# Three transformer blocks on one core: how the attention and MLP halves end

## Chip, cores and metric

The kernel runs on one core of one Trainium2 chip. The metric is the device time of one execution in microseconds (us); lower is better. The program is one launch; every stage follows the one before on the same core.

## What is computed

Four sequences of 512 tokens with 288 channels (`x`) and one conditioning vector per sequence (`cond`) go through a conditioned rotation and then three transformer blocks. Cut to what matters here:

```python
for l in (1, 2, 3):
    m = silu(cond) @ W_ada + b_ada                      # six rows per sequence
    y = layernorm(x) * (1 + scale) + shift
    q, k, v = split(y @ W_qkv + b_qkv)                  # 16 heads of 18
    o = softmax(q k^T / sqrt(18)) v
    x = x + gate_att * (o @ W_proj + b_proj)
    y = layernorm(x) * (1 + scale) + shift
    x = x + gate_mlp * mlp_l(y)                         # 288 -> 1152 -> 288, gelu
```

In block 2 `mlp_l` is a mixture of four experts, of which each token takes two; the kernel computes all four and weights them. Products are made exact enough by splitting each fp32 operand into a high and a low fp16 part ("parts" in the names); three products of parts stand for one.

## The kernel before

The program is a first stage (`prepare_and_rotate`, the modulation rows and the rotation) and then, for each block, `attention_half` and `mlp_half`: seven pieces one behind the other.
An attention half takes the four sequences (b = 0 to 3) in 16 units each (U = 0 to 15). A unit makes the transposed scores of four heads for 128 keys (`scores`, L1208), their exponentials on ScalarE (`exps`, L1075) and the averages of values (`weighted`, L1220, the unit before). Beside it stand pieces of other work, at fixed units: the maxima of coming scores (`scores_for_max` L1191, `take_max` L1306), the next sequence's q, k and v, and what is left of the sequence before, in four tiles of 128 tokens t:

- `by_token` (L1162): TensorE transposes the averages to rows of tokens, at U = 7, 9, 11, 13;
- `o_rows` (L1334, L1335): VectorE divides by the sums, which gathers the tile in SBUF;
- `tokens_split` with `split_o` (L882 to L888): GpSimd splits it into fp16 parts, four operations;
- `by_channel` (L1169): TensorE transposes the parts, at U = 8, 10, 12, 14; ScalarE copies them (`o_channels`, L1091);
- `proj_tile` (L1177): TensorE's projection, at U = 9, 11, 13, 15; `branch` (L1343): VectorE scales and adds the bias;
- `update` (L985, L987): GpSimd multiplies by the gate and adds to x.

For the last sequence no units are left, and the same four tiles follow as a tail: TensorE transposes tiles 0 and 1, then for each t channel tile t, projection t, token tile t + 2. There VectorE splits, and GpSimd makes the updates. The buffers are few: two PSUM slots of 1024 columns (`mx`, in the order of `max_ring`) hold in turn maxima, token tiles and projections, three slots of 512 (`st`, `score_ring`) hold scores and channel tiles; each waits until the user before has been read. In SBUF `on`, `o16` and `y` have two slots each.

In the last sequence's unit 11 VectorE also splits the first weight matrix of the MLP half (W1), whose fp32 form has been loaded into the staging buffer: `split_next_weights`, four operations (L1367 to L1371), behind its other work of that unit. Then SyncE loads W2 into the same buffer (L118) for the MLP half.

GpSimd issues some DMAs itself: the two that bring each row of maxima beside the stacked queries (`max_row`, L968), four times for each sequence, and 18 for the first sequence's queries (`stack_rows`, L788) in attention half 1 and at the end of MLP halves 1 and 2, where they serve the next attention half. The MLP half's stream on GpSimd is otherwise short: powers for the layer norm (L1615, L1617) and the low parts of the next q and k.

## Time and profile before

| | us |
|---|---|
| three runs | 1941.75, 1946.73, 1947.29 |
| median | 1946.73 |
| the profiled execution | 1948.81 |
| its span | 1947.1 |
| TensorE busy | 1673.3 (86%) |
| VectorE busy | 1185.4 (61%) |
| ScalarE busy | 1037.5 (53%) |
| GpSimd busy | 462.1 (24%) |
| granted TensorE clock, mean | 0.955 of full |

The profile describes one execution. Its span is the time from the first to the last recorded instruction; the execution's own time is 1.7 us more. The first stage ends at about 307 us, attention half 1 runs to about 630, MLP half 1 to 768, attention half 2 to 1062, MLP half 2 to 1522, attention half 3 to 1824, MLP half 3 to the end.

### The profile page before, as it was taken

How to read it: one execution, taken by the hardware profiler on the slowest of the kernel's cores; microseconds unless marked ns; L12 is line 12 of the kernel's file. 1: busy time of each engine (PE TensorE's matmuls, PEld its weight loads, DVE VectorE, ACT ScalarE, POOL GpSimd, SP SyncE). 2: the span in 40 equal slices, each digit the busy share in tenths (PEclk: the TensorE clock that was granted, in tenths of full speed). 3: DMA queues.
4: the chain of work that ended last, by engine and by line, in shares of the span. 5: the costliest groups of instructions: out<-in, count | busy, mean ns of one | idle time of the engine just before them, and what ended most of it. 6: DMA issues, size and time to landing. Idle time of an engine off the chain costs nothing. (4 is left out here: it accounts for less than half of the span.)

```text
span 1947.1 us, 28399 instructions
## 1 busy us (share of the span) xinstructions
PE 1673.3 (86%) x10090; PEld 807.3 (41%) x10090; DVE 1185.4 (61%) x2547; ACT 1037.5 (53%) x1950; POOL 462.1 (24%) x755
## 2 busy tenths in 40 slices
PE   7899976788876996888876999999999688887798
PEld 2335624223322663323323666666666222232465
DVE  4566634777773674677764774455544676675465
ACT  1311103576773663676774654555556477766454
POOL 1111133325433014325433000000003234353100
PEclk9999998799997998899998999999999799999799
DMA  5130002111101103011102101010101111010000
GB/s 149 34 76 1 1 1 79 44 27 31 38 1 31 50 1 86 21 26 29 38 1 57 60 1 61 1 61 3 33 1 34 52 38 33 18 26 29 1 16 35
DMA packets 43389, 64.49 MB, mean 33 GB/s; under 512 B 12920, under 2 KB 30976, under 8 KB 43250
## 3 DMA queue, kind: packets, MB, share of 16 engines
q1 hardware_dynamic: 38450, 59.82, 11.3%
q0 software_dynamic: 4800, 2.87, 0.6%
q8 instruction: 82, 1.34, 0.3%
q14 instruction: 57, 0.47, 0.1%
HBM read 38.76 MB, written 2.39 MB: 21 GB/s over the span
## 5 line engine op out<-in xcount | busy, mean ns | idle before, releaser
L1306 DVE TENSOR_REDUCE a_minus_max<-a_mx 128x2 f32<-128x1024 f32 x384 | 466.9, 1224 | 186.3 <-PE a_mx L1191 181.7
L1075 ACT ACTIVATE a_exp_scores<-a_st 128x512 f32<-128x512 f32 x768 | 417.2, 598 | 159.1 <-PE a_st L1208 147.3
L1878 DVE TENSOR_TENSOR m_hidden_parts<-m_hidden,m_hidden_parts 128x512 f16<-128x512 f32 x216 | 148.8, 690 | 304.3 <-ACT m_hidden L1691 304.1
L1691 ACT ACTIVATE m_hidden_parts<-m_hidden,mlp_b 128x512 f16<-128x512 f32 x216 | 148.3, 686 | 195.7 <-PE m_hidden L81 195.5
L81 PE MATMUL m_hidden<-h_mlp_parts,w_parts 128*128 128x512 f16 x864 | 216.0, 387 | 19.9 <-PEq L821 19.9
L1752 PE MATMUL m_out<-m_w_even,m_hidden_parts 128*128 128x288 f16 x1728 | 231.6, 286 | 0.0
L1208 PE MATMUL a_st<-q_stack,k_stack 55*128 55x512 f16 x768 | 153.6, 392 | 76.7 <-ACT a_exp_scores L1075 73.5
L1220 PE MATMUL a_av<-a_exp_scores,a_v_with_ones 128*32 128x512 f32 x1536 | 212.5, 628 | 2.5 <-ACT a_o_T L1082 2.5
L1191 PE MATMUL a_mx<-k_stack,q_stack 54*128 54x512 f16 x768 | 156.0, 401 | 53.6 <-DVE a_minus_max L1306 33.1
L1752 PEld LDWEIGHTS m_out<-m_w_even,m_hidden_parts 128*128 128x128 f16 x1728 | 168.7, 98 | 64.2
L1208 PEld LDWEIGHTS a_st<-q_stack,k_stack 55*128 55x128 f16 x768 | 41.9, 93 | 298.5 <-ACT a_exp_scores L1075 194.7
L1691 ACT ACTIVATE m_hidden<-m_hidden,mlp_b 128x512 f32<-128x512 f32 x216 | 147.0, 681 | 0.0
L1615 POOL TENSOR_TENSOR m_ln_rstd<-m_ln_var_eps,minus_half 128x4 f32<-128x4 f32 x11 | 12.3, 1120 | 539.7 <-DVE m_ln_var_eps L1800 539.7
L81 PEld LDWEIGHTS m_hidden<-h_mlp_parts,w_parts 128*128 128x128 f16 x864 | 85.3, 99 | 104.9 <-issue 28.3
L1752 PE MATMUL m_out<-m_w_odd,m_hidden_parts 128*128 128x288 f16 x864 | 115.2, 286 | 0.0
L354 ACT ACTIVATE squares_unused<-qr_rows 64x289 f32<-64x289 f32 (+31 forms) x64 | 26.7, 417 | 155.6 <-DVE qr_rows L554 155.6
L81 PE MATMUL m_hidden<-h_mlp_parts,m_w_odd 128*128 128x512 f16 x432 | 105.0, 379 | 0.0
L968 POOL DMA_DIRECT2D q_stack<-a_minus_max_T x96 | 50.6, 530 | 223.5 <-DVE a_minus_max_T L1315 223.2
L1752 PEld LDWEIGHTS m_out<-m_w_odd,m_hidden_parts 128*128 128x128 f16 x864 | 84.3, 98 | 32.4
L375 PE MATMUL bank<-qr_rows,identity 64*64 64x288 f32 (+42 forms) x128 | 69.8, 647 | 21.8 <-DVE qr_rows L554 17.5
L779 POOL TENSOR_TENSOR qk_parts<-h_or_qk,qk_parts 108x512 f16<-108x512 f32 (+1 forms) x55 | 63.7, 1159 | 103.7 <-ACT h_or_qk L1065 63.7
L311 POOL TENSOR_TENSOR norm<-norm,exponent_half 64x1 f32<-64x1 f32 x64 | 34.7, 543 | 205.8 <-ACT squares_unused L354 205.8
(286 smaller groups left out, 2466.3 us busy)
## 6 DMA issues: line engine op xcount, KB each, us to landing
k_stack<-qk_parts SPq DMA_DIRECT2D x252, 36.0 KB
raw_weights<-in_w SPq DMA_DIRECT2D x6, 1152.0 KB, 5.7
q_stack<-qk_parts SPq DMA_DIRECT2D x108, 54.0 KB
ada_weights<-in_ada_w SPq DMA_DIRECT2D x2, 1944.0 KB, 15.4
raw_weights<-in_w SPq DMA_DIRECT2D x3, 1296.0 KB, 6.2
m_w_raw<-in_w SPq DMA_DIRECT2D x3, 1296.0 KB, 6.5
raw_weights<-in_qkv_w SPq DMA_DIRECT2D x3, 864.0 KB, 5.3
raw_weights<-in_w SPq DMA_DIRECT2D x18, 144.0 KB, 6.2
```

The source lines that it names most:

```text
L81: mm = pe.matmul(out, part_of(lhs, c, l, lhs_cols), part_of(rhs, c, r, rhs_cols), start=(n == 0), stop=(n == len(PASSES) - 1))
L375: pe.matmul(bank[k % 2][0:D0, k:C], pick, AT[:, k:C], start=True, stop=True).then_inc(s_bc, 1)
L779: return eng.tensor_tensor(lo, src, hi, ALU.subtract)
L968: pool.dma_start(QS[64 * par + KS_ROWS:64 * par + KS_ROWS + 1, b % 2, 2 * g:2 * g + 2, :], MT[8 * par:8 * par + 8, k % 2, :]).then_inc(s_m ...
L1075: act.activation(E[:, U % 2, hd, :], st_slots[n % NST][:], ACT.Exp, scale=float(D) ** -0.5 / ROW_ONE).then_inc(s_str, 1)
L1191: mm = pe.matmul(to[:, par * 512:(par + 1) * 512], QS[at0:at0 + KS_ROWS, b % 2, p, t * 128:(t + 1) * 128], KS[at0:at0 + KS_ROWS, b % 2, p, ...
L1208: pe.matmul(to[par][:], KS[64 * par:64 * par + KS_ROWS + 1, b % 2, 2 * g + p, j * 128:(j + 1) * 128], QS[64 * par:64 * par + KS_ROWS + 1, ...
L1220: m = pe.matmul(av[32 * hd:32 * hd + 32, :], V[:, b % 2, j, 4 * g + hd, :], E[:, U % 2, hd, :], start=(j == 0), stop=(j == 3))
L1306: dve.tensor_reduce(MX[:, (4 * b + p // 2) % 2, :].rearrange("p (i j) -> p i j", i=2)[:, :, at0:at0 + 1].squeeze(2), mx_slots[MM[key] % 2] ...
L1691: a = act.activation(to, hb[f % 3][:], ACT.Gelu_apprx_tanh, bias=b1[:, n, f:f + 1], scale=1.0 / WS)
L1752: mm = pe.matmul(ob[t][:, 0:C], Hs[:, a, f % 3, t * 128:(t + 1) * 128], W2[n % 2][:, w, f, :], start=(f == 0 and q == 0), stop=(f == NF - ...
L1878: dve.tensor_tensor(Hs[:, 1, f % 3, :], g32[:, F % 2, :], Hs[:, 0, f % 3, :], ALU.subtract).then_inc(s_hs, 1)
```

## The change

In the attention half's tail the order is one list, `LAST_TILES`: token tiles 0, 1, 2, channel 0, token 3, projection 0, then channel and projection in turn; `max_ring` follows it. The splits are divided: VectorE makes those of tiles 0 and 2, GpSimd 1 and 3. The updates too: GpSimd 0 and 2, VectorE 1 and 3. Tiles 2 and 3 use a spare space in the exponentials' buffer (`E[:, 0]`, free once unit 14's averages are done) instead of the two slots of `on` and `o16`, so that they wait for no earlier tile; GpSimd clears the padding in it. There are separate semaphores for even and odd splits and for GpSimd's updates.

W1's split is six operations, a high and a low one for each of three chunks, at units 10 (two), 11, 12 (two) and 14 of the last sequence; SyncE's load of W2 waits for three low ones.

```diff
--- before.py
+++ after.py
@@ -244,7 +244,7 @@
         s_gr = sem("gate_rows_out")
-        block = ctx.enter_context(nc.Block())
+        block = ctx.enter_context(nc.Block(no_gpsimd_drain=True))
         NG = 4
@@ -685,6 +685,9 @@
 NST = 3
+WEIGHTS_AT = {10: ((0, False), (1, False)), 11: ((0, True),), 12: ((2, False), (1, True)), 14: ((2, True),)}
+LAST_TILES = ("tok", 0), ("tok", 1), ("tok", 2), ("chan", 0), ("tok", 3), ("proj", 0), ("chan", 1), ("proj", 1), ("chan", 2), \
+    ("proj", 2), ("chan", 3), ("proj", 3)
 XB = 5 * 128
@@ -724,12 +727,9 @@
                 yield "proj", b - 1, (U - 9) // 2
-    yield "tok", B - 1, 0
-    yield "tok", B - 1, 1
-    for t in range(NT):
-        yield "proj", B - 1, t
-        if t + 2 < NT:
-            yield "tok", B - 1, t + 2
+    for what, t in LAST_TILES:
+        if what != "chan":
+            yield what, B - 1, t
@@ -866,8 +866,8 @@
         s_yg, s_x, s_ones, s_pool = sem("branch_gated"), sem("x_updated"), sem("ones_beside_v"), sem("pool_order")
-        s_pad = sem("pad_cleared")
-        block = ctx.enter_context(nc.Block())
+        s_pad, s_on_last, s_x_last = sem("pad_cleared"), [sem("o_split_even"), sem("o_split_odd")], sem("x_updated_even")
+        block = ctx.enter_context(nc.Block(no_gpsimd_drain=True))
@@ -876,16 +876,26 @@
-        def split_o(eng, b, t, sem, n):
-
-            src, to = on[:, t % 2, :], o16[:, t % 2, :]
+        spare = E[:, 0, :, :].rearrange("p h q -> p (h q)")
+        on_spare = spare[:, 0:2 * C].rearrange("p (t c) -> p t c", t=2)
+        o16_spare = spare[:, 2 * C:2 * C + XB].bitcast(F16).rearrange("p (t c) -> p t c", t=2)
+
+        def on_of(b, t):
+            return on_spare[:, t - 2, :] if b == B - 1 and t >= 2 else on[:, t % 2, :]
+
+        def o16_of(b, t):
+            return o16_spare[:, t - 2, :] if b == B - 1 and t >= 2 else o16[:, t % 2, :]
+
+        def split_o(eng, b, t, sem, n, done):
+
+            src, to = on_of(b, t), o16_of(b, t)
             eng.tensor_copy(to[:, 0:C], src).then_inc(sem, 1)
             eng.wait_ge(sem, n + 4)
-            eng.sem_inc(s_on, 1)
+            eng.sem_inc(done, 1)
@@ -920,7 +930,7 @@
-            sp.wait_ge(s_w, 2)
+            sp.wait_ge(s_w, NK)
             load_w2(sp, io, T["staging"], T["mlp_of"][l][0], T["s_raw"])
@@ -971,11 +981,13 @@
                 pool.wait_ge(s_mmr, gathered(("tok", b, t)))
-                if t >= 2:
+                if b == B - 1 and t >= 2:
+                    pool.wait_ge(s_pad, 2)
+                elif t >= 2:
                     pool.wait_ge(s_st, ST["chan", b, t - 2] + 1)
                     pool.wait_ge(s_st, ST["chan", b - 1, t + 2] + 1)
-                split_o(pool, b, t, s_pool, done.n)
+                split_o(pool, b, t, s_pool, done.n, s_on if b < B - 1 else s_on_last[1])
                 done.pass_by(4)
@@ -983,8 +995,8 @@
                 pool.tensor_tensor(yt, yt, gbc[:, b, :], ALU.mult).then_inc(s_yg, 1)
-                pool.wait_ge(s_yg, NT * b + t + 1)
-                pool.tensor_tensor(xt, xt, yt, ALU.add).then_inc(s_x, 1)
+                pool.wait_ge(s_yg, NT * b + (t if b < B - 1 else t // 2) + 1)
+                pool.tensor_tensor(xt, xt, yt, ALU.add).then_inc(s_x if b < B - 1 else s_x_last, 1)
@@ -1024,11 +1036,16 @@
                         low(b + 2, 0)
-            for t in range(NT):
-                update(B - 1, t)
+            pool.wait_ge(s_av, 16 * B - 1)
+            pool.memset(o16_spare[:, :, C + 2 * CR:3 * 128], 0.0).then_inc(s_pad, 1)
+            tokens_split(B - 1, 1)
+            tokens_split(B - 1, 3)
+            update(B - 1, 0)
+            update(B - 1, 2)
             for i in range(2):
                 pool.wait_ge(s_md[i], 16 * 4 * B)
-            pool.wait_ge(s_x, NT * B)
+            pool.wait_ge(s_x, NT * (B - 1))
+            pool.wait_ge(s_x_last, 2)
@@ -1163,10 +1180,13 @@
             def by_channel(b, t):
-                pe.wait_ge(s_on, NT * b + t + 1)
-                to = score_slot(("chan", b, t))[:].bitcast(F16)
+                if b < B - 1:
+                    pe.wait_ge(s_on, NT * b + t + 1)
+                else:
+                    pe.wait_ge(s_on_last[t % 2], t // 2 + 1)
+                to, src = score_slot(("chan", b, t))[:].bitcast(F16), o16_of(b, t)
                 for k in range(5):
-                    tr = pe.transpose(to[:, k * 128:(k + 1) * 128], o16[:, t % 2, k * 128:(k + 1) * 128], ident16[:])
+                    tr = pe.transpose(to[:, k * 128:(k + 1) * 128], src[:, k * 128:(k + 1) * 128], ident16[:])
                 tr.then_inc(s_st, 1)
@@ -1268,13 +1288,8 @@
             weighted(B - 1, 15)
-            by_token(B - 1, 0)
-            by_token(B - 1, 1)
-            for t in range(NT):
-                by_channel(B - 1, t)
-                proj_tile(B - 1, t)
-                if t + 2 < NT:
-                    by_token(B - 1, t + 2)
+            for what, t in LAST_TILES:
+                {"tok": by_token, "chan": by_channel, "proj": proj_tile}[what](B - 1, t)
@@ -1328,16 +1343,23 @@
                 o = mx_slots[n % 2][:, 0:512].rearrange("p (h e) -> p h e", e=32)
-                if NT * b + t >= 2:
+                if b == B - 1 and t >= 2:
+                    dve.wait_ge(s_av, 16 * B - 1)
+                    dve.wait_ge(s_mmr, gathered(("tok", b, t - 1)))
+                elif NT * b + t >= 2:
                     dve.wait_ge(s_on, NT * b + t - 1)
                 link(dve.reciprocal(rs[:], o[:, :, D:D + 1].squeeze(2)))
-                dve.tensor_tensor(on[:, t % 2, :].rearrange("p (h d) -> p h d", d=D), o[:, :, 0:D],
+                dve.tensor_tensor(on_of(b, t).rearrange("p (h d) -> p h d", d=D), o[:, :, 0:D],
                                   rs[:].unsqueeze(2).to_broadcast([128, H, D]), ALU.mult).then_inc(s_mmr, 1)
                 n = MM["proj", b, t]
-                if NT * b + t >= 2:
+                if b == B - 1 and t == 2:
+                    dve.wait_ge(s_x_last, 1)
+                elif b == B - 1 and t == 3:
+                    dve.wait_ge(s_dve, link.n)
+                elif NT * b + t >= 2:
                     dve.wait_ge(s_x, NT * b + t - 1)
@@ -1352,24 +1374,32 @@
                 dve.wait_ge(s_mmr, gathered(("tok", B - 1, t)))
-                dve.wait_ge(s_on, NT * (B - 1) + t)
-                if t >= 2:
-                    dve.wait_ge(s_st, ST["chan", B - 1, t - 2] + 1)
+                if t == 0:
+                    dve.wait_ge(s_st, ST["chan", B - 2, t + 2] + 1)
                 else:
-                    dve.wait_ge(s_st, ST["chan", B - 2, t + 2] + 1)
-                split_o(dve, B - 1, t, s_dve, link.n)
+                    dve.wait_ge(s_pad, 2)
+                split_o(dve, B - 1, t, s_dve, link.n, s_on_last[0])
                 link.pass_by(4)
-            def split_next_weights():
-
-                src, (whole, low) = by_chunk(T["staging"]), T["w1_parts"]
-                dve.wait_ge(T["s_raw"], w1_raw)
-                link(dve.tensor_scalar(whole[:, 0, :, :], src[:, 0:2, :], WS, None, ALU.mult))
-                link(dve.tensor_scalar(low[:], src[0:KCH[2], 2, :], WS, None, ALU.mult))
-                dve.scalar_tensor_tensor(whole[:, 1, :, :], src[:, 0:2, :], WS, whole[:, 0, :, :], ALU.mult,
-                                         ALU.subtract).then_inc(s_w, 1)
-                dve.scalar_tensor_tensor(low[LOW_W, :], src[LOW_W, 2, :], WS, low[LOW_W, :], ALU.mult,
-                                         ALU.subtract).then_inc(s_w, 1)
+            def update(t):
+
+                yt, xt = y[:, t % 2, :], X[:, (B - 1) * NT + t, :]
+                dve.wait_ge(s_mmr, gathered(("proj", B - 1, t)))
+                link(dve.tensor_tensor(yt, yt, gbc[:, B - 1, :], ALU.mult))
+                link(dve.tensor_tensor(xt, xt, yt, ALU.add))
+
+            def split_next_weights(k, low):
+
+                src, (whole, rest) = by_chunk(T["staging"]), T["w1_parts"]
+                if k == 0 and not low:
+                    dve.wait_ge(T["s_raw"], w1_raw)
+                raw, hi = (src[:, k, :], whole[:, 0, k, :]) if k < 2 else (src[0:KCH[2], 2, :], rest[:])
+                if not low:
+                    link(dve.tensor_scalar(hi, raw, WS, None, ALU.mult))
+                elif k < 2:
+                    dve.scalar_tensor_tensor(whole[:, 1, k, :], raw, WS, hi, ALU.mult, ALU.subtract).then_inc(s_w, 1)
+                else:
+                    dve.scalar_tensor_tensor(rest[LOW_W, :], raw[LOW_W], WS, hi[LOW_W], ALU.mult, ALU.subtract).then_inc(s_w, 1)
@@ -1415,17 +1445,19 @@
                         mean_var(b + 2)
-                    if not nxt and U == 11:
-                        split_next_weights()
+                    if not nxt:
+                        for k, low in WEIGHTS_AT.get(U, ()):
+                            split_next_weights(k, low)
             o_rows(B - 1, 0)
             o_rows(B - 1, 1)
-            tokens_split(1)
+            o_rows(B - 1, 2)
+            tokens_split(2)
+            o_rows(B - 1, 3)
             for t in range(NT):
                 branch(B - 1, t)
-                if t + 2 < NT:
-                    o_rows(B - 1, t + 2)
-                    tokens_split(t + 2)
+                if t % 2:
+                    update(t)
@@ -1508,7 +1540,7 @@
         s_lo0 = T["s_lo0"][l + 1] if nxt else None
-        block = ctx.enter_context(nc.Block())
+        block = ctx.enter_context(nc.Block(no_gpsimd_drain=True))
         base_raw = T["raw_count"]
@@ -1630,6 +1662,7 @@
                 stack_rows(pool, T, 0, 0, Q_SLOTS, T["s_q0"][l + 1])
+            pool.wait_ge(s_rstd, B if nxt else B - 1)
         def _(act):
```

## Rows read from the trace of the kernel before

**Rows 1.** Timeline, attention half 1's tail (start us, us, engine, line, operation, what it writes<-reads)

```profile
605.63 0.60 ACT L1082 ACTIVATE a_o_T<-a_av 128x512 f32<-128x512 f32 x1 [3.30 <-PE a_av L1220]
...
617.51 1.62 PE L1177 MATMUL a_mx<-w_att_parts,a_o_parts 128*128 128x288 f16 x6 [0.86 <-ACT a_o_parts L1091]
...
620.76 1.62 PE L1177 MATMUL a_mx<-w_att_parts,a_o_parts 128*128 128x288 f16 x6 [0.86 <-ACT a_o_parts L1091]
...
622.73 0.46 DVE L1343 SCALAR_TENSOR_TENSOR a_branch<-a_mx,proj_bias 128x288 f32<-128x288 f32 x1 [2.79 <-PE a_mx L1177]
...
624.13 0.79 POOL L987 TENSOR_TENSOR x_tokens<-x_tokens,a_branch 128x288 f32<-128x288 f32 x1
...
630.22 2.72 PE L81 MATMUL m_hidden<-h_mlp_parts,w_parts 128*128 128x512 f16 x6 [7.61 <-PEq L821]
```

**Rows 2.** Timeline, attention half 2's tail

```profile
1041.96 0.60 ACT L1082 ACTIVATE a_o_T<-a_av 128x512 f32<-128x512 f32 x1 [3.86 <-PE a_av L1220]
...
1054.63 0.91 PE L1177 MATMUL a_mx<-w_att_parts,a_o_parts 128*128 128x288 f16 x6 [0.86 <-ACT a_o_parts L1091]
...
1057.18 0.79 POOL L987 TENSOR_TENSOR x_tokens<-x_tokens,a_branch 128x288 f32<-128x288 f32 x1
...
1061.78 2.72 PE L81 MATMUL m_hidden<-h_mlp_parts,w_parts 128*128 128x512 f16 x6 [6.12 <-PEq L821]
```

**Rows 3.** The line that closes attention half 1, 618 to 632 us: duration ns min/median/max

```profile
L821 POOLq DRAIN  x3: 34/95/4141, 625.2 to 629.9; - x3
```

**Rows 4.** The same of other ends: attention 2, MLP 1, MLP 2, first stage

```profile
L821 POOLq DRAIN  x3: 34/95/2669, 1058.3 to 1061.5; - x3
...
L1460 POOLq DRAIN  x3: 34/105/3831, 763.5 to 767.9; - x3
...
L1460 POOLq DRAIN  x1: 3844/3844/3844, 1507.9 to 1507.9; - x1
...
L166 POOLq DRAIN  x1: 46/46/46, 262.5 to 262.5; - x1
```

**Rows 5.** Groups by line: GpSimd's DMAs (count | busy us, mean ns | idle before)

```profile
L968 POOL DMA_DIRECT2D q_stack<-a_minus_max_T x96 | 50.6, 530 | 223.5 <-DVE a_minus_max_T L1315 223.2 <-issue 0.2
...
L788 POOL DMA_DIRECT2D q_stack<-qk_parts x54 | 27.5, 517 | 7.0 <-DVE qk_parts L779 6.4 <-POOL qk_parts L779 0.6
```

**Rows 6.** Timeline, ends of MLP halves 1 and 2

```profile
756.10 9.11 POOL L788 DMA_DIRECT2D q_stack<-qk_parts  x18 [0.30 <-POOL qk_parts L779]
...
768.18 3.71 ACT L1100 ACTIVATE a_v_with_ones<-identity 128x2048 f32<-128x2048 f32 x2 [10.69 <-PEq L1460]
...
1522.62 1.54 DVE L1287 BATCH_NORM_STATS2 a_ln_stats<-x_tokens 128x6 f32<-128x288 f32 x4 [0.92 <-PEq L1460]
```

**Rows 7.** Window 597 to 600: busy PE, PEld, DVE, ACT, POOL; granted clock; DMA

```profile
597.00:600.00 3.00, 2.78 (x15) 0.55 (x15) 0.00 (x0) 1.00 (x3) 1.59 (x2) 0.59 1.05 362
```

**Rows 8.** Timeline, last units of attention half 1

```profile
587.42 1.38 DVE L1367 TENSOR_SCALAR w_parts<-raw_weights 128x2304 f16<-128x2304 f32 x1
...
587.87 0.39 PE L1208 MATMUL a_st<-q_stack,k_stack 55*128 55x512 f16 x2
...
590.95 0.39 PE L1208 MATMUL a_st<-q_stack,k_stack 55*128 55x512 f16 x2
...
592.70 1.84 DVE L1371 SCALAR_TENSOR_TENSOR w_rest<-raw_weights,w_rest 32x1152 f16<-32x1152 f32 x1
...
594.46 0.39 PE L1208 MATMUL a_st<-q_stack,k_stack 55*128 55x512 f16 x2
...
597.01 0.45 PE L1169 MATMUL a_st<-identity,a_o_token_parts 128*128 128x128 f16 x5 [0.93 <-POOLq L888]
...
597.40 1.86 PE L1220 MATMUL a_av<-a_exp_scores,a_v_with_ones 128*32 128x512 f32 x8
```

**Rows 9.** Groups by line: VectorE's gather of a token tile

```profile
L1335 DVE TENSOR_TENSOR a_o_normalized<-a_mx,a_sum_inverse 128x288 f32<-128x288 f32 x48 | 22.0, 457 | 1.7
```

**Rows 10.** One operation of VectorE's split: duration ns min/median/max

```profile
L884 DVE TENSOR_TENSOR a_o_token_parts<-a_o_normalized,a_o_token_parts x12: 424/426/954, 608.2 to 1812.8; 128x256 f16<-128x256 f32 x12
```

## The prediction

> **What bounds the kernel now.** I read four views. First, the timeline around the ends of the halves, because there all engines stop for each other. Between one half's last instruction and the next half's first, nothing runs. After attention half 1 the last update on GpSimd ends at 624.13 + 0.79 = 624.92 and TensorE restarts at 630.22: a gap of 5.30 us [rows 1]. The same gap after half 2 lasts from 1057.18 + 0.79 = 1057.97 to 1061.78, 3.81 us [rows 2].
>
> Second, the sequencer's rows of the line that closes a half: GpSimd's first DRAIN there takes 4.14 us, begins at 625.2 and so fills most of the 5.30 us [rows 3]. At the ends of attention halves 2 and 3 it takes 2.67 us (two ends, one shown), at the end of MLP half 1 3.83 us, at the end of MLP half 2 3.84 us but from 1507.9, long before the other engines are done, and at the end of the first stage, where GpSimd had issued no DMA, 0.05 us [rows 4]. GpSimd issues 96 and 54 DMAs [rows 5]: by the code 32 in each attention half, 18 more in the first, 18 in MLP halves 1 and 2. The DRAINs fit a price per DMA issued since the last one: (4.141 - 2.669) / 18 = 0.082 us, times 32 is 2.62, plus 0.05 gives the 2.67. In the MLP halves the 18 descriptors are still being made (until 756.10 + 9.11 = 765.21 [rows 6]), so 3.8 instead of 1.5.
>
> Third, the tail of an attention half, from the last average in SBUF (605.63 + 0.60 = 606.23) to 624.92: 18.7 us [rows 1], and 15.4 us in half 2 (1042.56 to 1057.97) [rows 2]. TensorE there takes one tile after another: transposes, ScalarE's copy, projection. The difference is TensorE's clock: the first six matmuls of a projection take 1.62 us in half 1's tail, at 1.2 GHz, and 0.91 us in half 2's, at 2.4 [rows 1, 2]. Half 3 goes as half 1.
>
> Fourth, the last two units before it. VectorE's four operations on W1 run from 587.42 to 592.70 + 1.84 = 594.54 without a break; the next token tile's gather, whose transposes are done by then, comes behind them, so GpSimd's split of it is late and TensorE idles 0.93 us before 597.01. The eight matmuls behind it take 1.86 us, and the granted clock of these 3 us is 0.59 of full speed [rows 7, 8]. It stays low until the tail.
>
> **The change part by part.**
>
> *W1 in six pieces.* The same 7 us of VectorE work, now in pieces of at most 1.84 us [rows 8], around units that no longer have maxima to take. The gather of tile 3 is no longer late and the 0.93 us stall goes. Price of units 14 and 15 without it: unit starts are 587.87, 590.95, 594.46 [rows 8], so a unit with a channel transposition takes 3.08, one with a token transposition and a projection 3.51. Unit 14 is of the first kind: unit 15 would start at 597.54, its four exponentials end about 2.8 us later, two groups of averages (1.07 each) and the copy (0.6) follow, end about 603.1 instead of 606.23. That is 3.1 us, times three halves: **9.4 us**. Both ends: if the clock falls anyway, only the stall goes, 3 x 0.93 = 2.8 us. I take 9.4, because the clock held in the units before, with the same matmuls in them, until the stall. Next late is ScalarE's row of exponentials. The W2 load behind the last piece starts some 2 us later than 594.5; the MLP half needs it 20 us later, so nothing. Three semaphore increments instead of two: nothing.
>
> *The tail.* Now: token tiles 0 and 1, then 2, then channel 0. Transposition of tile 2 waits for VectorE's gather of tile 0 only and fits before tile 0's split is done. But the first projection shares its PSUM buffer with token tile 2, so it waits for VectorE to gather tiles 1 and 2 (0.46 us each [rows 9], and a reciprocal before it) behind tile 0's split: about 4.4 us after the copy, against 4.0 before, an estimate. After that, three cycles of channel, copy and projection without a token transposition; the last such cycle before was 617.51 to 620.76, 3.25 us [rows 1]. Last projection at 4.4 + 3 x 3.25 = 14.1 us, before 14.5: 0.4 less. Behind it, GpSimd's two updates ended 624.92 - 623.19 = 1.73 us after VectorE's bias step (622.73 + 0.46 [rows 1]); two on VectorE cost about 0.49 each, a tile of this size in 0.46 [rows 9] and the wait for the one before: 0.75 less. Together 1.1 us, three times: **3.3 us**. GpSimd's splits (tiles 1 and 3) are hidden behind projection 0 and projection 1; if that cover is gone, chan 1 comes about 0.5 us later each. Update 0 on GpSimd must be done before VectorE's bias step of tile 2; by my times it has over 1 us. Ends: 0 if the two engines hold each other up, and 9.7 if in halves 1 and 3 the clock also holds (3.2 us each, the difference of the 18.7 and 15.4).
>
> *The gaps.* With no GpSimd DRAIN on the path, the gap is what the end of MLP half 2 shows: VectorE restarts at 1522.62 after 0.92 us idle [rows 6]. The attention ends gain 5.30 - 0.9 = 4.4 and twice 3.81 - 0.9 = 2.9. At the end of MLP half 1 the restart is at 768.18 [rows 6]; GpSimd's descriptors last until 765.21 and I add 0.6 for clearing and barrier: 2.4 us, with 3.9 the upper end (if the others need not wait for them). Sum 4.4 + 5.8 + 2.4, about **12.5 us**. The end of MLP half 2, the first stage and the last half give nothing. The added wait on the rstd semaphore stands on GpSimd behind work long done, nothing queues behind it. New waits on the two split semaphores replace one; in the units nothing changes.
>
> A DRAIN of GpSimd stays in each end: the line has three DRAINs there [rows 3], the change removes one. One of the others, before the clear, could collect the DMAs in its turn. The trace cannot show its price then: lower end nothing (as the 0.03 to 0.10 us they take now), upper end the whole 0.082 per DMA again. I take nothing, since one of them belongs to the clearing of semaphores and may simply drop the account, but I keep the other end as a rival.
>
> Sum: 9.4 + 3.3 + 12.5 = **25.2 us** off the span of 1947.1. The profiled execution took 1948.8, 2.1 above the median of 1946.7 (0.1%). So 1946.7 - 25.2 = **1921.5 us**.
>
> **The rivals.**
>
> *The walk moves.* The last DRAIN of each end collects the DMAs instead. For it: the price goes by count since the last DRAIN, wherever that stands. Against: only the argument above. Then the gaps are 0.9 + 4.1 and twice 0.9 + 2.6 (0.9 us gained in all), MLP half 1 gains nothing, and at the end of MLP half 2, where the walk was hidden, 18 x 0.082 = 1.5 us come onto the path. 9.4 + 3.3 + 0.9 - 1.5 = 12.1: 1934.6 us. This is also the case that the change does not do what it says. Chance 0.22.
>
> *The clock falls anyway* in units 14 and 15: 25.2 - 6.6 = 18.6, 1928.1 us. For it: TensorE is less busy once the maxima are done. Chance 0.15.
>
> *VectorE and GpSimd block each other in the tail.* One operation of VectorE's split takes 0.43 us and 0.95 at most [rows 10], the long ones where GpSimd updates beside it. If each of GpSimd's 12 operations of a tail cost VectorE these 0.53 us on the path, 19 us go: 1946.7 - 6.2 = 1940.5 us. Against: TensorE's cycle, not VectorE, sets the tail. The Trainium skill, "SBUF — State Buffer", section "SBUF: two separate sides", says that the two engines share one pair of ports as an exclusive lock for a whole instruction. The row agrees with such a wait, and by the rule alone this rival would be the forecast for a tail bound by VectorE. Chance 0.06.
>
> *Slower: both remaining DRAINs walk, and dearly.* At 18 DMAs the row of MLP half 1 is 3.83, or 0.21 us per DMA, the dearest. If one walk over the 150 DMAs costs 0.21 each and the other 0.082, that is 44 us against the 13.3 taken away; less the 13.6 gained elsewhere, 17 us lost: 1963.8 us. It decides from a sum of 0.22 us per DMA on ((13.3 + 13.6 + 5.8) / 150). Nothing in the rows speaks for a walk paid twice. Chance 0.03.
>
> **Numbers.** Forecast 0.54. A measurement of this kernel can tell about 0.3%, 5.8 us. Faster by more: 0.54 + 0.22 + 0.15 and half of the port case, less what falls short in them, 0.92; within 0.3%: 0.05; slower: 0.03. Range: downward the forecast with the clock held in the tails and at the MLP starts (six matmuls in 2.72 us at 630.22 [rows 1]), some 10 us, 1911; upward through the moved walk with a little less, 1938.
>
> **What would show it.** GpSimd's longest DRAIN in the closing rows under 0.2 us, gaps near 1 us: right. A DRAIN of 2.6 to 4.1 us after the range clear: the walk moved. No 0.93 us stall at the channel transposition of unit 14 and eight averages in 1.07 us: the pieces work. Last bias step to half's end about 1.4 us. The forecast is wrong if gaps stay above 3 us or the tail exceeds 18 us.

## Result and profile after

The changed kernel took 1914.99 us (median of 4 runs, 1911.91 to 1919.44) against 1947.01 us of the kernel before (4 runs, 1941.75 to 1950.2): ratio 0.9831, 95% interval 0.98 to 0.9862. A second set of 5 runs gave 1915.37 us and 0.9844 (0.9819 to 0.9869) against runs of before around 1945.22. So 30 to 32 us are gone, where 25.2 were forecast and 1921.5 us expected. The profiled execution after took 1911.91 us (span 1910.2), the lowest of its four.

The tail of attention half 1, timeline (start, duration, engine, line and operation, idle time before it and its releaser); it answers to [rows 1]:

```profile
601.85 0.60 ACT L1099 ACTIVATE a_o_T<-a_av 128x512 f32<-128x512 f32 x1 [1.78 <-PE a_av L1240]
...
606.94 0.90 PE L1197 MATMUL a_mx<-w_att_parts,a_o_parts 128*128 128x288 f16 x6 [0.27 <-DVE a_exp_scores L1353]
...
609.23 0.90 PE L1197 MATMUL a_mx<-w_att_parts,a_o_parts 128*128 128x288 f16 x6 [0.98 <-DVE a_exp_scores L1353]
...
610.85 1.11 POOL L997 TENSOR_TENSOR a_branch<-a_branch,gates_att 128x288 f32<-128x288 f32 x1 [0.18 <-DVE a_branch L1365]
611.34 0.93 DVE L1389 TENSOR_TENSOR x_tokens<-x_tokens,a_branch 128x288 f32<-128x288 f32 x1
...
611.38 0.91 PE L1197 MATMUL a_mx<-w_att_parts,a_o_parts 128*128 128x288 f16 x6 [0.86 <-ACT a_o_parts L1108]
...
613.01 0.46 DVE L1365 SCALAR_TENSOR_TENSOR a_branch<-a_mx,proj_bias 128x288 f32<-128x288 f32 x1 [0.74 <-POOL x_tokens L999]
...
613.55 0.91 PE L1197 MATMUL a_mx<-w_att_parts,a_o_parts 128*128 128x288 f16 x6 [0.86 <-ACT a_o_parts L1108]
...
614.69 0.46 DVE L1365 SCALAR_TENSOR_TENSOR a_branch<-a_mx,proj_bias 128x288 f32<-128x288 f32 x1 [1.23 <-PE a_mx L1197]
...
615.68 0.46 DVE L1389 TENSOR_TENSOR x_tokens<-x_tokens,a_branch 128x288 f32<-128x288 f32 x1
...
617.31 0.44 ACT L1676 ACTIVATE m_w_even<-raw_weights 128x288 f16<-128x288 f32 x1 [3.82 <-PEq L821]
617.34 0.56 PE L81 MATMUL m_hidden<-h_mlp_parts,w_parts 128*128 128x512 f16 x1 [2.75 <-PEq L821]
```

The last copy ends at 602.45 (606.23 before). The four projections start at 606.94, 609.23, 611.38 and 613.55; six matmuls take 0.90 us, so the clock is up. The last bias step starts at 614.69, VectorE ends the half at 615.68 + 0.46 = 616.14, and TensorE restarts at 617.34, ScalarE at 617.31: a gap of 1.17 us where [rows 1] had 5.3. The tail takes 13.7 us where it took 18.7.

The closing lines, by line, of attention half 1 and of MLP half 1 (count: shortest/median/longest ns, first and last start); they answer to [rows 3, 4]:

```profile
L821 POOLq DRAIN  x2: 43/71/99, 616.6 to 617.0; - x2
...
L1492 POOLq DRAIN  x2: 46/672/1299, 750.4 to 752.0; - x2
```

Two DRAINs of GpSimd are left in each end, 0.10 and 0.04 us at the attention ends. At MLP half 1's end one takes 1.30 us, from 750.4 to 751.7; GpSimd's last DMA starts at 751.1 and takes 0.5 us there (as in [rows 6]), so its descriptors are still being written. Where SyncE issues these DMAs instead ("The gap that is left after MLP half 1", below), the same DRAIN takes 0.10 us. Last work 748.53, restart 752.27, a gap of 3.7 us.

TensorE from unit 14's first exponential to the end of the last copy (called units 14 and 15 below), and in the tail, for the three attention halves in turn (window: its length, TensorE busy, granted clock, DMA share, GB/s). After:

```profile
594.75:602.45 7.70, 5.36 (x42) 1.00 0.56 172
602.45:616.13 13.68, 7.80 (x64) 1.00 0.01 2
1015.75:1023.45 7.70, 5.36 (x42) 1.00 0.56 172
1023.45:1037.13 13.68, 7.80 (x64) 1.00 0.00 1
1765.12:1772.82 7.70, 5.36 (x42) 1.00 0.57 174
1772.82:1786.50 13.68, 7.80 (x64) 1.00 0.00 1
```

Before:

```profile
594.95:606.23 11.28, 8.10 (x42) 0.70 0.38 118
606.23:624.92 18.69, 11.39 (x64) 0.63 0.01 1
1031.28:1042.56 11.28, 8.10 (x42) 0.70 0.38 118
1042.56:1057.97 15.41, 7.58 (x64) 1.00 0.00 1
1789.87:1801.10 11.23, 8.03 (x42) 0.70 0.39 120
1801.10:1819.98 18.88, 11.59 (x64) 0.63 0.00 0
```

The same 42 and 64 matmuls in both. Before, the clock was 0.70 in all three pairs of units and 0.63 in two of three tails; after, it is 1.00 in all six stretches. The tail does not inherit the units' clock: in half 1 before it was 0.50 from 597.6 to 604.3, 1.00 from 604.5 to 611.1 and 0.50 from 611.3 to the end. So it was back before the tail began at 606.23 and fell again 5 us into it. In half 3 it went the same way, and in half 2 it was back before the tail and stayed.

The spans of the two profiled executions differ by 36.9 us. From the ends and restarts: gaps 11.5 us (4.1, 2.6 and 2.6 at the attention ends, 2.3 after MLP half 1, and 0.07 and 0.08 lost at the two others), units 14 and 15 up to the copy 3.58 + 3.58 + 3.53 = 10.7, tails 5.0 + 1.7 + 5.2 = 11.9. The remaining 2.8 us lie in other stretches (4.0 won in attention half 3 ahead of the last unit 14, 2.6 lost in MLP half 2, 1.4 won in all others together). The two executions were also 1.8 us above and 3.1 us below the medians of their kernels. The medians differ by 32.0.

### The profile page after: what moved, and what is told of

It is laid out like the page before. It is cut to its first block and busy times, and to the rows that moved or that the text cites. A ratio compares the mean times of both kernels' runs of the same rounds, so it can differ in the third digit from the quotient of the medians.

```text
span 1910.2 us, 28438 instructions
## 1 busy us (share of the span) xinstructions
PE 1658.2 (87%) x10090; PEld 801.8 (42%) x10090; DVE 1184.6 (62%) x2541; ACT 1036.8 (54%) x1950; POOL 461.5 (24%) x770
## 3 DMA queue, kind: packets, MB, share of 16 engines
q0 software_dynamic: 4800, 2.87, 0.6%
q8 instruction: 82, 1.34, 0.3%
## 5 line engine op out<-in xcount | busy, mean ns | idle before, releaser
L1240 PE MATMUL a_av<-a_exp_scores,a_v_with_ones 128*32 128x512 f32 x1536 | 206.6, 612 | 2.5 <-ACT a_o_T L1099 2.5
```

The costliest lines, as they stand in the source:

```text
L1240: m = pe.matmul(av[32 * hd:32 * hd + 32, :], V[:, b % 2, j, 4 * g + hd, :], E[:, U % 2, hd, :], start=(j == 0), stop=(j == 3))
```

## Experiments

Three parts make eight combinations; all were timed. T is the new tail, W the six pieces, D the DRAIN left out. Tails are those of the three halves in one profiled execution. The median comes from 5 to 20 executions, and the profiled one isn't always near it: that of T took 1938.99 us where its other five took 1930.35 to 1933.57, that of W was the longest of 12 (1942.21), that of D + T the shortest of six (1918.32). So a row's tails need not be those behind its median.

| kernel | median us | ratio to before, 95% | tails, us |
|---|---|---|---|
| before | 1943.27 to 1945.22 | 1 | 18.7, 15.4, 18.9 |
| D | 1937.21 | 0.996 (0.9943 to 0.9976) | 18.8, 18.6, 18.7 |
| W | 1939.1 | 0.9969 (0.9953 to 0.9986) | 19.9, 19.9, 16.6 |
| T | 1931.79 | 0.9939 (0.9922 to 0.9957) | 17.9, 15.6, 13.7 |
| D + W | 1924.28 | 0.99 (0.9876 to 0.9923) | 18.7, 17.3, 16.6 |
| D + T | 1924.61 | 0.9893 (0.9872 to 0.9915) | 16.0, 13.7, 14.0 |
| W + T | 1923.32 | 0.9888 (0.9867 to 0.991) | 13.7, 13.7, 13.7 |
| D + W + T (after) | 1915.37 | 0.9844 (0.9819 to 0.9869) | 13.7, 13.7, 13.7 |

**D alone**, on the kernel before:

```diff
-block = ctx.enter_context(nc.Block())
+block = ctx.enter_context(nc.Block(no_gpsimd_drain=True))
```

> Edit: the kernel before, with only GpSimd's DRAIN left out at the ends of the halves (and the wait on the rstd semaphore that stands for it). Theory A, each part gives what the two traces show for it: gaps of about 1.2 us at the three attention ends instead of 5.27, 3.77 and 3.80, and 3.7 instead of 6.0 at the end of MLP half 1, so 11.5 us off the time of before, near 1935.5 us, ratio 0.994; the tails stay at 18.7, 15.4 and 18.9 us, since nothing in this edit touches TensorE's clock there. Theory B, the small gaps come of the other two parts (the transfers are done sooner relative to the end): gaps stay above 2.5 us, ratio 0.998 or more. Theory C, the shorter stop also keeps the granted clock up at the starts of the MLP halves: 3 us more, ratio 0.9925.

Gaps of 1.11, 1.08 and 1.10 us at the attention ends and 3.74 after MLP half 1, as theory A has them; theory B falls. So does theory C: MLP half 1 took 132.2 us, 131.9 before. By line:

```profile
L821 POOLq DRAIN  x6: 39/72/95, 624.1 to 1812.0; - x6
```

By the ratio 7.8 us are gone (the medians differ by 6.1), not 11.5. In this execution half 2's tail ran at the low clock too (18.6 us against 15.4), 3.2 us in a stretch that the edit doesn't touch: the clock of one tail is worth as much as one gap. Whether the edit makes that fall likelier one trace can't show.

**W alone**, on the kernel before:

```diff
+WEIGHTS_AT = {10: ((0, False), (1, False)), 11: ((0, True),), 12: ((2, False), (1, True)), 14: ((2, True),)}
-if not nxt and U == 11:
-    split_next_weights()
+if not nxt:
+    for k, low in WEIGHTS_AT.get(U, ()):
+        split_next_weights(k, low)
```

> Edit: the kernel before, with only the W1 split in six pieces. Theory A, the 0.93 us stall of unit 14 is what lowers the clock, and the clock then stays low through the tail: units 14 and 15 up to the last copy give 3.6 us in each half (10.7 us), and the tails of halves 1 and 3 fall from 18.7 to 15.4 us as half 2's, 6.7 us more: 17.4 us, near 1929.5 us, ratio 0.991. Theory B, the tail lowers the clock by its own idling, whatever goes before: only the 10.7 us, near 1936 us, ratio 0.9945, tails of 18.7 us stay.

The same windows as above: half 1, and half 3's tail:

```profile
596.74:604.44 7.70, 5.36 (x42) 1.00 0.57 172
604.44:624.29 19.85, 12.56 (x64) 0.57 0.00 1
...
1797.71:1814.31 16.60, 9.03 (x64) 0.90 0.00 0
```

Units 14 and 15 take 7.70 us at clock 1.00 in all three halves, so the first half of both theories holds. But the old tail fell to 0.57 and 0.56 in halves 1 and 2 and took 19.9 us, longer than before: theory A, which gave the clock in the tail to W1, is wrong. Theory B is right that the tail lowers the clock by itself, though not that its length stays. By the ratio 6.0 us are gone (the medians differ by 4.2).

**T alone**: the kernel before with the new order and the shared splits and updates.

> Edit: the kernel before, with only the new end of an attention half (order of the transposes, splits and updates shared), W1 in one piece and the DRAIN kept. Theory A, the new order saves 1.7 us a half at full clock and about as much at the low one: tails near 17 us in halves 1 and 3 and 13.7 in half 2, 5.2 us in all, near 1941.8 us, ratio 0.9973; the stall of 0.93 us in unit 14 stays. Theory B, the new order brings the clock back by itself: 13.7 us in all three tails, 11.9 us, near 1935 us, ratio 0.994. The two can't add up to the 32 us with the other parts both ways: if this one holds A and the W1 edit alone gives the 6.7 us of the clock, the clock belongs to W1.

Tails of 17.9, 15.6 and 13.7 us, with the granted clock at 0.64, 0.79 and 1.00: what the order gives depends on the clock that it keeps, and neither theory describes all three. By the ratio 11.9 us are gone, theory B's figure; the profiled execution was 7.2 us above the median, and the tails behind the median may have been as short as B says, which no trace shows. The gaps were 2.84, 1.34 and 2.90 us though the DRAIN is there. End of half 1:

```profile
621.00 0.79 POOL L998 TENSOR_TENSOR x_tokens<-x_tokens,a_branch 128x288 f32<-128x288 f32 x1
...
623.80 0.46 DVE L1388 TENSOR_TENSOR x_tokens<-x_tokens,a_branch 128x288 f32<-128x288 f32 x1
...
627.11 1.01 PE L81 MATMUL m_hidden<-h_mlp_parts,w_parts 128*128 128x512 f16 x2 [4.41 <-PEq L820]
```

GpSimd's last update ends at 621.79 and its 4.1 us DRAIN starts while VectorE works until 624.26. So the new tail hides part of the DRAIN, and the two terms of my sum were not independent.

**D + T**, the kernel after with W1 in one piece:

> Edit: the kernel after with the split of W1 in one piece again (four operations at unit 11). Theory A, the stall lowers the clock in unit 14 and it mostly does not come back in the tail: the 3.6 us a half before the last copy are lost and 4.2 us in two tails of three, 19 us in all, near 1934 us. Theory B, the parts only add: 10.7 us, near 1926 us, tails of 13.7 us.

9.2 us more than after, and theory A's 19 didn't come. Units 14 and 15 take 9.9, 8.6 and 9.9 us (5.2 us lost), the tails 2.6 us more. In half 2 the stall was there and the clock stayed at 1.00:

```profile
594.75:604.63 9.88, 6.71 (x42) 0.83 0.43 134
604.63:620.59 15.96, 9.71 (x64) 0.79 0.01 2
1022.45:1031.00 8.55, 5.37 (x42) 1.00 0.50 156
1031.00:1044.69 13.69, 7.81 (x64) 1.00 0.00 1
```

A stall of this size thus goes with a fall of the clock often, not always. Over all traces of this document with such a stall (0.92 to 1.19 us idle before unit 14's channel transposition) the clock fell in units 14 and 15 in 12 of 18 halves; without it (0.10 us idle) it stayed at 1.00 in 24 of 24.

**W + T**, the kernel after with the DRAIN put back:

> Edit: the kernel after with GpSimd's DRAIN put back at the ends of the halves. Theory A, only the gaps come back, and less than the 11.5 us, since GpSimd now ends before VectorE and its DRAIN starts under VectorE's updates (gaps of 2.83, 1.34 and 2.89 us in the tail-only kernel): about 1.7 + 1.7 + 3.2 at the attention ends and 2.3 after MLP half 1, 9 us more than after, near 1924 us. Theory B, the DRAIN also matters to the clock: tails of 17 to 18 us come back in some half, 1928 us or more.

As theory A: gaps 4.39, 2.87, 2.89 and 6.04 us, over all ends 8.8 us more in the trace, and 7.9 in the median; the DRAIN takes 4141 ns again and the tails stay at 13.7.

**D + W**, the old tail kept:

> Edit: the kernel before with GpSimd's DRAIN left out and W1 in six pieces, the old tail kept: the corner that is missing among the combinations. Theory A, the old order itself lets the clock fall in the tail (tails of 18.6 to 19.9 us with either edit alone): ratios multiply, 0.996 x 0.997 = 0.993, near 1931 us, at least two tails above 18 us. Theory B, only the sum of the three parts is worth more because any two of them hold the clock: 0.99 or less, tails of 15.4 us.

Between the two. The median of 1924.28 is that of theory B, the tails are nearer to A's: the clock fell somewhere in each of them (0.63, 0.80, 0.90).

```profile
601.25:619.91 18.66, 11.37 (x64) 0.63 0.00 1
...
1028.40:1045.73 17.33, 10.03 (x64) 0.80 0.00 1
...
1780.55:1797.12 16.57, 8.87 (x64) 0.90 0.00 0
```

**The kernel after once more.**

> Edit: none, the kernel after once more. Its tails took 13.7 us at full clock in all three halves of the one profiled execution; a tail of its order in the W1-whole kernel took 17.95 us where the clock had fallen (projection matmuls 0.235 us apart instead of 0.122). Theory A, the three parts together hold the clock every time: three tails of 13.7 us again, a median near 1915 us. Theory B, it was chance in that one execution: at least one tail of 17 us or more, and a spread of the runs of 8 us or more.

Tails of 13.69, 13.68 and 13.69 us. The tails are theory A's. Theory B's spread came nevertheless: 1910.14 to 1920.87 us. The profiled execution was the lowest of the five, and the tails of the others are in no trace. Their mean granted clock over the whole kernel is: 0.970 and 0.969 in the two shortest, 0.963 in the longest. Where in the kernel it was lower isn't known.

**Where W1 stands, or in how many pieces.** In the kernel after:

```diff
-WEIGHTS_AT = {10: ((0, False), (1, False)), 11: ((0, True),), 12: ((2, False), (1, True)), 14: ((2, True),)}
+WEIGHTS_AT = {11: ((0, False), (1, False), (2, False), (0, True), (1, True), (2, True))}
```

> Edit: the kernel after, with the six pieces of the W1 split all at unit 11 in the old place. Theory A, what counts is where the 7 us stand, not in how many instructions they come: the stall before the channel transposition of unit 14 is back, units 14 to 15 take 4 to 5.3 us instead of 3.1, as with W1 in one piece (1924.6 us), near 1924 us, ratio 0.989. Theory B, pieces under 1.3 us let the other work of VectorE in between: like the kernel after, 0.984.

1921.79 us, ratio 0.9889 (0.9867 to 0.9911). From the first exponential of unit 14 to that of unit 15 it takes 4.18, 4.18 and 5.41 us instead of 3.08. Timeline:

```profile
592.22 1.35 DVE L1402 SCALAR_TENSOR_TENSOR w_rest<-raw_weights,w_rest 32x1152 f16<-32x1152 f32 x1
...
593.89 0.46 DVE L1353 TENSOR_TENSOR a_o_normalized<-a_mx,a_sum_inverse 128x288 f32<-128x288 f32 x1
...
594.92 0.67 POOL L894 TENSOR_TENSOR a_o_token_parts<-a_o_normalized,a_o_token_parts 128x256 f16<-128x256 f32 x1
...
596.04 0.45 PE L1189 MATMUL a_st<-identity,a_o_token_parts 128*128 128x128 f16 x5 [1.18 <-POOLq L898]
```

The gather of tile 3 comes behind the last piece (592.22 + 1.35), GpSimd's split behind that, and the transposition is 1.18 us late. It is the place that counts, theory A. The tails were 15.4, 15.4 and 17.5 us.

**The sharing.** The kernel after with all four splits on VectorE and all four updates on GpSimd:

```diff
-            tokens_split(B - 1, 1)
-            tokens_split(B - 1, 3)
-            update(B - 1, 0)
-            update(B - 1, 2)
+            for t in range(NT):
+                update(B - 1, t)
...
             o_rows(B - 1, 2)
-            tokens_split(2)
+            tokens_split(1)
             o_rows(B - 1, 3)
             for t in range(NT):
                 branch(B - 1, t)
-                if t % 2:
-                    update(t)
+                if t < 2:
+                    tokens_split(t + 2)
```

> Edit: the kernel after, with the new order of the transposes kept, but all four splits of the tail on VectorE and all four updates on GpSimd. Theory A, the order alone sets TensorE's cycle and the sharing gives only the quicker end behind the last bias step (1.45 us of GpSimd's updates and 0.25 before them, against 0.95 us on VectorE): tails of 14.4 us instead of 13.7, 2.2 us more than the kernel after, near 1917 us, ratio to before 0.9845. Theory B, the sharing carries the cycle: with two more splits of 1.1 us each on VectorE between its bias steps the cycle of 2.17 us grows to 3 us, tails of 16 to 17 us, 8 us more in all, near 1923 us, ratio 0.988.

1924.91 us, 0.9905 (0.9885 to 0.9924), near theory B. Half 2's tail, nearly all at full clock, shows why it takes 15.84 us:

```profile
1038.81 0.91 PE L1195 MATMUL a_mx<-w_att_parts,a_o_parts 128*128 128x288 f16 x6 [0.86 <-ACT a_o_parts L1106]
1038.97 0.90 DVE L894 TENSOR_TENSOR a_exp_scores<-a_exp_scores 128x256 f16<-128x256 f32 x1
...
1039.67 0.85 POOL L999 TENSOR_TENSOR x_tokens<-x_tokens,a_branch 128x288 f32<-128x288 f32 x1
1039.79 0.76 DVE L895 COPY a_exp_scores<-a_exp_scores 128x32 f16<-128x32 f16 x1
...
1042.07 0.91 PE L1195 MATMUL a_mx<-w_att_parts,a_o_parts 128*128 128x288 f16 x6 [0.86 <-ACT a_o_parts L1106]
```

A split of VectorE beside GpSimd's update takes 0.90 and 0.76 us in the operations that take 0.42 and 0.17 alone (the same in this tail at 1036.76 and 1037.10), and projection 2 starts 3.26 us after projection 1 instead of 2.15, projection 3 another 2.60 later instead of 2.17. In halves 1 and 3 the clock fell as well (0.63 and 0.76, tails of 18.3 and 17.8 us).

**The price of the DRAIN.** The kernel before, with each DMA of a row of maxima in two halves:

```diff
-                    pool.dma_start(QS[64 * par + KS_ROWS:64 * par + KS_ROWS + 1, b % 2, 2 * g:2 * g + 2, :],
-                                   MT[8 * par:8 * par + 8, k % 2, :]).then_inc(s_md[k % 2], 16)
+                    for half in range(2):
+                        pool.dma_start(QS[64 * par + KS_ROWS:64 * par + KS_ROWS + 1, b % 2, 2 * g + half:2 * g + half + 1, :],
+                                       MT[8 * par + 4 * half:8 * par + 4 * half + 4, k % 2, :]).then_inc(s_md[k % 2], 16)
...
```

> Edit: the kernel before, with each of the 32 DMAs by which GpSimd puts the rows of maxima into the stack in a half made as two of half the size, so 64 DMAs for the same bytes. Theory A, GpSimd's first DRAIN at an attention end costs 0.082 us for each DMA issued since the last one: 0.05 + 64 x 0.082 = 5.3 us in halves 2 and 3 (2.67 before), and 6.8 us in half 1 (4.14), gaps 2.6 us longer. Theory B, the price goes by bytes or by the rows moved: 2.67 and 4.14 us stay. Four DMAs now stand at a unit where two stood, some 0.5 us of GpSimd each, beside work.

```profile
L821 POOLq DRAIN  x9: 34/95/6754, 625.3 to 1838.9; - x9
...
L821 POOLq DRAIN  x3: 34/95/5282, 1068.6 to 1074.5; - x3
```

6.75 us with 82 DMAs, 5.28 with 64, 4.14 with 50, 2.67 with 32: 0.082 us for each one issued; halving the bytes of each took nothing off. In all 1.0129 (1.0092 to 1.0165) from two executions, some 25 us; the longer gaps are 7.8 of them and the tails (16.2, 19.9, 19.9 us) 3.0, the rest was not traced further.

**The gap that is left after MLP half 1.**

```diff
 stack_rows(sp, T, 0, 1, K_SLOTS[7:9], T["s_stk"][l + 1])
+sp.wait_ge(s_lo0, NLOW)
+stack_rows(sp, T, 0, 0, Q_SLOTS, T["s_q0"][l + 1])
...
-pool.wait_ge(s_lo0, NLOW)
-stack_rows(pool, T, 0, 0, Q_SLOTS, T["s_q0"][l + 1])
```

> Edit: the kernel after, with the 18 DMAs that put the next attention half's Q into its stack issued by SP behind its K DMAs, not by GpSimd, at the ends of MLP halves 1 and 2. Theory A, GpSimd's descriptors (issued until 750.4, 1.9 us after the last work) are what keeps the gap after MLP half 1 at 3.7 us: it falls to 1.2 us, 2.5 us less than after, near 1912.5 us, nothing after MLP half 2. Theory B, Q now lands behind K, and TensorE's first products of the attention half wait for it: 0 to 3 us more. Theory C, the gap stays, because it is the landing of the DMAs that the end waits for: no difference.

1929.72 us, 0.9915 (0.9892 to 0.9938): 14 us lost to the kernel after, none of the three theories. SyncE's queue (SP), by line:

```profile
L788 SPq DMA_DIRECT2D k_stack<-qk_parts x27: 697/698/925, 729.1 to 748.7; - x27
...
L788 SPq DMA_DIRECT2D q_stack<-qk_parts x18: 697/698/716, 749.5 to 762.4; - x18
```

SP needs 0.70 us for each of these DMAs and had 27 of them until 749; 18 more end at 763.1, and the gap is 15.7 us, 11.9 more. In the kernel after, SP's last one starts at 748.9 and GpSimd's last at 751.1, both behind the last work at 748.53: both would have to end sooner.

**A version beyond the change.** The kernel after with one transposition ahead:

```diff
-... ("tok", 3), ("proj", 0), ("chan", 1), ("proj", 1), ("chan", 2), ("proj", 2), ("chan", 3), ("proj", 3)
+... ("tok", 3), ("proj", 0), ("chan", 1), ("chan", 2), ("proj", 1), ("chan", 3), ("proj", 2), ("proj", 3)
...
-            tokens_split(2)
             o_rows(B - 1, 3)
+            tokens_split(2)
```

> Edit: the kernel after, with channel transposition t + 1 issued ahead of projection t from the second on, and VectorE's gather of token tile 3 ahead of its split of tile 2. Theory A, TensorE's cycle of 2.17 us in the tail is the wait for ScalarE's copy (0.70 us) and the latencies around it, since each channel transposition stands behind the projection before: projections 2 and 3 then start 1 to 2 us sooner, the tail takes 11.8 us instead of 13.7, 5.7 us in all, near 1909 us, ratio 0.9815. Theory B, VectorE and GpSimd hold each other up (an addition of 0.93 us beside GpSimd's, where the same takes 0.46 alone, and a bias step that waits 0.74 us for GpSimd's update of x), and more of their work now coincides: tails of 13 us or more, a ratio as for the kernel after, 0.984.

```profile
612.45 0.90 PE L1197 MATMUL a_mx<-w_att_parts,a_o_parts 128*128 128x288 f16 x6
...
613.60 0.90 PE L1197 MATMUL a_mx<-w_att_parts,a_o_parts 128*128 128x288 f16 x6
...
614.61 0.91 PE L1197 MATMUL a_mx<-w_att_parts,a_o_parts 128*128 128x288 f16 x6
...
616.72 0.88 POOL L999 TENSOR_TENSOR x_tokens<-x_tokens,a_branch 128x288 f32<-128x288 f32 x1
616.99 0.93 DVE L1389 TENSOR_TENSOR x_tokens<-x_tokens,a_branch 128x288 f32<-128x288 f32 x1
```

Projections 2 and 3 follow after 1.15 and 1.01 us, and the tails take 12.6, 12.6 and 12.7 us. That is 1.1 us each, 3.3 in all, six tenths of what theory A gave: VectorE's last update now stands beside GpSimd's and takes 0.71 + 0.93 us, where it took twice 0.46 in the kernel after. 1913.21 us and 0.9837 (0.9818 to 0.9856) can't be told from the kernel after.

## Why the forecast was right, and where its sizes were off

*The gaps*, 12.5 us forecast, 11.5 found. The price per DMA is shown (0.082 us, by the doubled DMAs), and that no other DRAIN takes it over: the rival of the moved walk is refuted at every end, and with it the dear one. The attention ends keep 1.1 to 1.2 us, not 0.9. After MLP half 1 2.3 us went, 2.4 forecast. The edit alone gave 7.8 us by the ratio, and undone in the kernel after it cost 7.9 in the median, less than the gaps: alone it met a longer half-2 tail in its trace, and with the new tail GpSimd ends first, so part of its DRAIN would be hidden (the undoing brings back 8.8 us of gaps, not 11.5).

*W1*, 9.4 us forecast, 10.7 found in the trace. The stall went, unit 15 starts 3.08 us after unit 14 as worked out, and the clock held, in every half where the pieces were spread, so the rival of the clock that falls anyway is refuted for these units. From unit 15's scores (597.35) to the end of the copy it took 5.10 us, where my sum of exponentials, averages and copy had 5.6. Alone 6.0 us of it reached the end by the ratio; in its trace two old tails ran longer than before, at a lower clock. Undone, it cost 9.2. One reading of the forecast was wrong without effect on the sum: the low clock did not stay until the tail, it was back at 604.5.

*The tail* is the step that failed: 3.3 us forecast, 11.9 found, more than its upper end of 9.7. The way to the first projection was right (4.5 us, forecast 4.4), and so was the end (1.45 us from the start of the last bias step, forecast 1.4). Two sizes were wrong. The cycle of channel transposition, copy and projection was taken as 3.25 us from a row of half 1, which ran at the low clock [rows 1]; at full clock it takes 2.17. And the clock held in all three tails, which I had kept as an end of the range. Half 2, at full clock before and after, gives the share of each: the order is worth 1.7 us there, where 1.1 were forecast. Taken for all three halves, an estimate, that makes 5.2 us, and the other 6.7 of the 11.9 are the clock in halves 1 and 3.

That it holds goes with W1 spread and the new shared order together: then 15 tails of 15 in five executions had their four projections at full clock (three of these executions were the lowest of their sets). With W1 in one place or the sharing undone (T, D + T, the pieces at unit 11, no sharing) the granted clock was under 0.9 in 8 of 12, with the old order and W1 spread it was 0.9 or less in 6 of 6. All tails, W1 spread or not, began at a granted clock of 1.00. In the old order it fell 2.3 to 5.1 us behind the copy in 13 of 15 halves, in the new order and its variants in 3 of 27. Every old tail has TensorE idle for 1.5 us, from 1.1 us behind the copy, until VectorE has split tile 0; none of the new ones has. Half 1 before:

```profile
608.89 0.45 PE L1169 MATMUL a_st<-identity,a_o_token_parts 128*128 128x128 f16 x5 [1.52 <-DVEq L888]
```

That this stop lets the clock go is likely but not shown: no run changes it alone, three new tails lost the clock as early without it, and two old ones kept it past 10 us with it.

*VectorE and GpSimd in the tail.* The rival named a real cost: VectorE's addition takes 0.93 us beside GpSimd's multiplication of 1.11, and 0.46 alone, and the bias step of tile 2 waits 0.74 us for GpSimd's update. The Trainium skill, "SBUF — State Buffer", section "SBUF: two separate sides", has the two engines share ports as an exclusive lock; the rows nearly agree: GpSimd's multiplication and VectorE's addition each take longer in turn. A full wait of the addition for the end of the multiplication (611.96) and 0.46 us behind it would end at 612.42; it ended at 612.27. But TensorE's cycle set the tail, as the forecast had it, and the new sharing lets them meet less than the old one would: without it the meetings cost 1.1 us in one cycle and 0.4 in the next.

The sum in the trace is thus 11.5 + 10.7 + 11.9 = 34.1 us against 25.2, and the medians, 32.0 and 29.9 us apart, lie between, inside the range. The three edits alone multiply to 0.996 x 0.9969 x 0.9939 = 0.9868; together they gave 0.9844. With the intervals of all four ratios (0.9819 to 0.9869 for the last) this difference isn't clear, so the times alone don't show whether the parts help each other. The traces show signs both ways: the new tail hides part of the DRAIN, so that these two overlap, and it kept its clock every time only with W1 spread.

## To carry to other kernels

A closing barrier can cost what was issued long before it: count GpSimd's DMAs since its last DRAIN, and see which engine ends last before counting the saving. Take a duration for a sum from a row at the clock that the changed kernel will have there, and keep the duration at either level beside it. When transfers are moved to another queue, add up that queue's issue times to the end of the stage first.

## What was not expected

SP took 0.70 us to issue one DMA of the K stack (27 in 20 us), more than GpSimd's 0.505 for one of the Q stack. The old tail took 19.9 us in two halves of W alone and in two with the doubled DMAs, all behind units 14 and 15 at a clock of 1.00; behind units at 0.70 it took 15.4 to 18.9 us. The five executions of the kernel after in the second set spread by 10.7 us; in the two profiled ones MLP half 2 took 463.8 and 461.1 us.
